# One transpose for the inner block of both heads and sequences, and feed-forward begun among the last pairs

## The chip, the cores and the metric

One core of a Trainium2 (trn2) chip runs one launch of the kernel. The metric is device time in microseconds of that launch. TensorE is written PE, VectorE DVE, ScalarE ACT, GpSimd POOL and SyncE SP in the profile.

## The reference

One pre-norm block over x of 32 sequences x 256 positions x 128 channels, float32:

- `x = x + attention(layernorm(x))`, where `h = silu(x W1 + b1) W2 + b2`, `qkv = h Wg + bg`, 16 heads of 64; a query i may see key j only if `j < i + 64` (causal, with a look-ahead of 64); softmax, product with v, output projection `Wo`, `bo`.
- `x = x + gelu(layernorm(x) w1 + b1) w2 + b2`, with 512 hidden channels.

Of the 128 queries of block 0 of a sequence (0 to 127), only 64 to 127 see any key of 128 to 191, and none sees a later key.

## The kernel before, in words

All of x stays in SBUF (`x_all`). The work goes in 16 groups of two sequences (512 positions, 4 blocks of 128); a group has 8 pairs of heads, so there are 128 pairs. A slot is one sequence of one pair. Products that need float32 precision are three fp32r matmuls of a high and a low part (`split_product`, L192 to L196); the scores are such a product too, while probabilities are transposed and multiplied with v in plain float32.

In pair u of a group, TensorE's queue (`unit`, L618) is written out by hand: scores of both sequences (`scores`, L559), the product with v of pair u-2 (`values`, L600), k and q of pair u+1 (`do`, L514), transposes of pair u-1 (`transposes`, L585), the output product of pair u-3, and the tasks of the pair (`TASKS`, L242: products for v of the next pairs and group, and h of the next group). The other engines' queues stand beside it:

- VectorE: `row_maxima` (L1013) adds the mask to the scores of a slot, writes them to `probs` and keeps the row minimum (the scores are negated); `reciprocals`; low parts of k and q; and `probs_t_out` (L1065).
- ScalarE: exponentials with row sums (L792), high parts of k and q, its half of the copies of transposed probabilities (`probs_t_out`, L827), the result of the product with v (L831), and once a group the output bias (`projection_out`, L837).
- GpSimd: `normalise` (L348), four scalings of a slot's probabilities by the reciprocal sums, and the high and low parts of the result (`values_parts`, L358).

A row of `probs` holds a slot's probabilities, 896 columns: head 0 of block 0 (192 keys), head 1 of block 0 with its windows of 64 in reversed order, then block 1 of both heads (256 keys each). So columns 128 to 255 are head 0's and head 1's keys 128 to 191 for block 0: the inner, shared block. `transposes` sends seven 128x128 transposes a slot into the two score banks of that sequence, `s_ps[b][0]` and `s_ps[b][1]`: three for head 0, the shared one (L593) and three for head 1. ScalarE copies head 0's 384 columns, VectorE head 1's (L1067), and VectorE writes the shared one for both heads (columns 64 to 127) with the other head's half multiplied by zero (L1069, `own_half`). Scores of the next pair but one into the same banks wait for both copies (`pt_ready`).

After the last pair come the leftovers of attention and the feed-forward (16 chunks of 512 positions, one for each group). A step (L749 on TensorE, L943 on ScalarE, L1209 on VectorE, L492 on GpSimd) does, for each quarter k of the hidden channels, the down product of chunk c and the hidden product of chunk c+1, and between them transposes y of chunk c-1 and the normalised inputs of chunk c+2. ScalarE applies gelu to each quarter and casts the first three to the high part, VectorE subtracts for their low parts; GpSimd makes both parts of the fourth (`f_g_parts`, L481). VectorE also takes moments of chunk c+3 (`moments`, L995) and normalises it (`normal_x`, L1005), with the inverse deviation by GpSimd's `pow` (`inverse_deviations`, L339) between them. Moments of chunk 1 are taken in pair 3 of the last group, those of chunk 2 only after its last pair. Stores go out by chunk from SyncE's queue.

```python
for n, j, i in ((0, 1, 1), (1, 0, 1), (1, 0, 0)):
    at = PROBS_OFF[hd][i] + (P * j, (P * (1 - j), WINDOW)[1 - i])[hd]
    last = pe.transpose(s_ps[b][hd][:, SEQ * n + P * i:SEQ * n + P * (i + 1)], own[:, at:at + P], ident[:, :])
last.then_inc(t_done, 1)
```

## Time and profile before

| | |
|---|---|
| three runs | 1175.36, 1177.69 (median), 1178.67 us |
| the profiled execution's own time | 1176.08 us |
| its span, first to last instruction | 1174.3 us |
| mean granted TensorE clock | 0.995 |
| TensorE matmul busy | 1155.2 us (98%), 9624 matmuls |
| ScalarE busy | 1008.5 us (86%) |
| VectorE busy | 911.2 us (78%) |
| GpSimd busy | 839.0 us (71%) |

Times in the profile are microseconds from the start of the span. Matmuls are pipelined: a record's duration runs over into the next one's, so the price of one in a run is the distance between starts. An idle time before an instruction stands in brackets with what ended it.

### The profile page before, as it was taken

To read this page: it belongs to the slowest core of one execution; us is meant where nothing else is said; L and a number is where in the kernel's file an instruction comes from. 1 tells how busy PE (TensorE), PEld (TensorE's weight loads), DVE (VectorE), ACT (ScalarE), POOL (GpSimd) and SP (SyncE) were. 2 spreads that over 40 slices of the span, in tenths; PEclk is the share of its full clock that TensorE was granted. 3 is DMA by queue.
4 is the path that set the end of the run, shared out by engine and by line. 5 is a ranking of instruction groups with operands and counts; after the bars stand their busy time and mean duration, and the time that the engine had idled before them with its cause. 6 is when DMAs were issued, how large, how long until landed. Compare 5 with 4: busy or idle time off the path is not lost.

```text
span 1174.3 us, 32940 instructions
## 1 busy us (share of the span) xinstructions
PE 1155.2 (98%) x9624; PEld 946.5 (81%) x9624; DVE 911.2 (78%) x3638; ACT 1008.5 (86%) x3045; POOL 839.0 (71%) x1468
## 2 busy tenths in 40 slices
PE   8999999999999999999999999999999999998998
PEld 7778888888888888888888888888888888876776
DVE  6777777777777777777777777777778777857996
ACT  6888888888988888988889888889888888876886
POOL 6787867777777768677777777686777777765653
PEclk9999999999999999999999999999999999999999
DMA  6100000000000000000000000000000000000111
GB/s 185 55 1 3 2 0 0 0 0 0 0 0 0 0 0 0 0 0 0 0 0 0 0 0 0 0 0 0 0 0 0 0 0 1 2 1 16 39 36 54
DMA packets 13107, 11.58 MB, mean 10 GB/s; under 512 B 657, under 2 KB 10385, under 8 KB 13073
## 3 DMA queue, kind: packets, MB, share of 16 engines
q1 hardware_dynamic: 13072, 11.16, 3.2%
q8 instruction: 17, 0.28, 0.1%
q14 instruction: 18, 0.14, 0.0%
HBM read 6.96 MB, written 4.19 MB: 10 GB/s over the span
## 4 chain that ended last, share of the span: by engine, by line
PE 89%; DVE 7%; ACT 2%; issue 1%; POOL 1%; DVEq 0%; POOLq 0%; ACTq 0%
PE bank L614 18%; PE bank L582 17%; PE bank L596 14%; PE bank L194 13%; PE bank L195 11%; PE bank L196 11%; DVE xn L1009 3%; PE bank L593 2%; DVE o_lo L991 1%; ACT work L799 1%; DVE stats L997 1%; DVE x_all L1207 1%; PE bank L521 1%; PE bank L547 1%; PE bank L661 0%
## 5 line engine op out<-in xcount | busy, mean ns | idle before, releaser
L354 POOL TENSOR_SCALAR work<-work,inv_sum 128x192 f32<-128x192 f32 (+1 forms) x1024 | 451.6, 461 | 233.0 <-DVE inv_sum L1030 230.4
L799 ACT ACTIVATE work<-work,row_min 128x192 f32<-128x192 f32 (+1 forms) x1024 | 482.1, 473 | 119.7 <-DVE row_min L1021 119.7
L1021 DVE CUSTOM_DVE_ANT_0 work<-bank,mask 128x192 f32<-128x192 f32 (+1 forms) x1024 | 333.4, 387 | 140.2 <-PE bank L582 138.4
L614 PE MATMUL bank<-work,v 128*64 128x256 f32 (+1 forms) x2048 | 222.9, 360 | 1.0 <-ACT work L829 1.0
L596 PE MATMUL bank<-ident,work 128*128 128x128 f32 x1536 | 216.5, 272 | 0.0
L596 PEld LDWEIGHTS bank<-ident,work 128*128 128x128 f32 x1536 | 183.5, 140 | 17.3 <-issue 0.3
L799 ACT ACTIVATION_READ_ACCUMULATOR work<-work,row_min 128x1 f32 x1024 | 194.2, 190 | 0.0
L614 PEld LDWEIGHTS bank<-work,v 128*64 128x64 f32 x2048 | 136.3, 137 | 61.2 <-issue 2.4
L365 POOL TENSOR_TENSOR o_lo<-o_f,o_hi 128x512 fp32r<-128x512 f32 x128 | 165.5, 1293 | 10.7
L582 PE MATMUL bank<-k_hi,q_hi 64*128 64x192 f32 (+1 forms) x1024 | 158.3, 304 | 2.1 <-DVE q_lo L992 0.7
L582 PE MATMUL bank<-k_lo,q_hi 64*128 64x192 f32 (+1 forms) x1024 | 144.3, 276 | 0.0
L992 DVE SCALAR_TENSOR_TENSOR k_lo<-bank,bias,k_hi 128x512 fp32r<-128x512 f32 (+1 forms) x129 | 95.6, 741 | 62.7 <-ACT k_hi L790 62.7
L582 PE MATMUL bank<-k_hi,q_lo 64*128 64x192 f32 (+1 forms) x1024 | 144.1, 276 | 0.0
L1067 DVE COPY work<-bank 128x384 f32<-128x384 f32 x256 | 140.3, 548 | 1.4 <-PE bank L596 1.4
L582 PEld LDWEIGHTS bank<-k_hi,q_hi 64*128 64x128 f32 x1024 | 98.7, 187 | 28.7 <-issue 14.3
L829 ACT COPY work<-bank 128x384 f32<-128x384 f32 x256 | 119.1, 465 | 0.0
L194 PE MATMUL bank<-h_hi,w_hi 128*128 128x512 f32 x254 | 113.3, 446 | 0.0
L195 PE MATMUL bank<-h_lo,w_hi 128*128 128x512 f32 x254 | 100.4, 395 | 0.0
L196 PE MATMUL bank<-h_hi,w_lo 128*128 128x512 f32 x254 | 100.1, 394 | 0.0
L582 PEld LDWEIGHTS bank<-k_lo,q_hi 64*128 64x128 f32 x1024 | 99.2, 188 | 0.0
L582 PEld LDWEIGHTS bank<-k_hi,q_lo 64*128 64x128 f32 x1024 | 98.9, 188 | 0.0
L992 DVE SCALAR_TENSOR_TENSOR q_lo<-bank,bias_q,q_hi 128x512 fp32r<-128x512 f32 (+1 forms) x129 | 95.3, 739 | 0.0
(147 smaller groups left out, 2348.7 us busy)
## 6 DMA issues: line engine op xcount, KB each, us to landing
out<-x_all SPq DMA_DIRECT2D x16, 256.0 KB, 2.3
x_all<-in_wgt SPq DMA_DIRECT2D x2, 448.0 KB, 4.7
x_all<-in_wgt SPq DMA_DIRECT2D x2, 256.0 KB, 4.5
late_raw<-in_wot SPq DMA_DIRECT2D x1, 512.0 KB, 6.2
late_raw<-in_fw SPq DMA_DIRECT2D x2, 256.0 KB, 6.7
x_all<-in_x SPq DMA_DIRECT2D x2, 128.0 KB, 2.3
x_all<-in_x SPq DMA_DIRECT2D x1, 256.0 KB, 6.4
x_all<-in_wgt SPq DMA_DIRECT2D x2, 64.0 KB, 2.0
```

The lines of the kernel that those rows point to most:

```text
L194: eng.matmul(out_ap, w[0], a[0], start=first, stop=False)
L195: eng.matmul(out_ap, w[0], a[1], start=False, stop=False)
L196: return eng.matmul(out_ap, w[1], a[0], start=False, stop=last)
L354: last = pool.tensor_scalar(a, a, inv_sum[:, s % 4, 2 * hd + i:2 * hd + i + 1], 1.0, ALU.mult, ALU.mult)
L365: pool.tensor_tensor(o_lo[:, p % 2, :], o_f32[:, :], o_hi[:, p % 2, :].bitcast(F32), ALU.subtract).then_inc(o_ready, 1)
L582: last = pe.matmul(dst, q[head, queries], own, start=n == 0, stop=n == 2)
L596: last = pe.transpose(s_ps[b][hd][:, SEQ * n + P * i:SEQ * n + P * (i + 1)], own[:, at:at + P], ident[:, :])
L614: last = pe.matmul(dst, v[:, 2 * b + j, head:head + HEAD_DIM], src, start=j == 0, stop=j == 1)
L799: last = act.activation(a, a, ACT.Exp, bias=row_min[:, s % 4, n:n + 1], scale=-1.0, accum_out=row_sum[:, s % 4, n:n + 1])
L992: return dve.scalar_tensor_tensor(out=dst, in0=src, scalar=bias[:, col:col + 1] if isinstance(col, int) else col, in1=hi.bitcast(F32), op0 ...
L1021: last = dve.tensor_tensor_reduce(out=probs[:, s % 4, PROBS_OFF[hd][i]:PROBS_OFF[hd][i] + KEYS[i]], in0=s_ps[s % 2][hd][:, M_OFF[i]:M_OFF[ ...
L1067: dve.tensor_copy(probs_t[:, b, 1, P:], s_ps[b][1][:, P:])
```

## The change

Queries of the second sequence of each group are taken with the two windows of 64 of each block swapped: q's product reads `h` that way, the mask is turned to match, and the output of that sequence comes out with its four windows reversed, which `projection_out` puts right. In block 0 of the second sequence the queries that see keys 128 to 191 are then rows 0 to 63, in the first sequence rows 64 to 127. GpSimd writes the second sequence's part of the shared block, normalised, into the idle rows of the first sequence's, and one transpose serves both.

```diff
+T_OFF = ({(1, 1): P, (0, 0): 2 * P, (0, 1): 3 * P}, {(0, 1): 0, (0, 0): P, (1, 1): 2 * P})
+T_SPAN = ((P, 4 * P), (0, 3 * P))
+T_SHARED = (3 * P, 4 * P)
+PV_TO = (((0, SEQ), (WINDOW, SEQ)), ((0, SEQ), (0, SEQ - WINDOW)))
...
             def normalise(g, s):
                 pool.wait_ge(inv_ready, g + 1)
+                if s % 2:
+                    pool.wait_ge(norm_done, g)
...
+                        scale = inv_sum[:, s % 4, 2 * hd + i:2 * hd + i + 1]
+                        at = PROBS_OFF[hd][i]
+                        if s % 2 and i == 0:
+                            inner = slice(P + hd * WINDOW, P + (hd + 1) * WINDOW)
+                            pool.tensor_scalar(probs[0:WINDOW, s % 4 - 1, inner], probs[0:WINDOW, s % 4, inner],
+                                               scale[0:WINDOW], 1.0, ALU.mult, ALU.mult)
+                            a = probs[:, s % 4, at + hd * WINDOW:at + hd * WINDOW + P]
+                        else:
+                            a = probs[:, s % 4, at:at + KEYS[i]]
+                        last = pool.tensor_scalar(a, a, scale, 1.0, ALU.mult, ALU.mult)
...
+            for half in range(2):
+                last = pool.tensor_scalar(mask_turned[half * WINDOW:(half + 1) * WINDOW, :, :],
+                                          mask[P - WINDOW - half * WINDOW:P - half * WINDOW, :, :], 1.0, 1.0,
+                                          ALU.mult, ALU.mult)
...
+                        split_product(pe, ps[:, seq(0)], w_parts(at), (h_hi[:, seq(0)], h_lo[:, seq(0)]))
+                        split_product(pe, by_half(ps[:, seq(1)]), w_parts(at), (
+                            swapped(h_hi[:, seq(1)]), swapped(h_lo[:, seq(1)]))).then_inc(q_done, 1)
...
+                if b:
+                    pe.transpose(s_ps[1][1][:, slice(*T_SHARED)], probs[:, s % 4 - 1, P:2 * P], ident[:, :])
                 for hd in range(2):
-                    if hd:
-                        pe.transpose(s_ps[b][1][:, 0:P], own[:, P:2 * P], ident[:, :])
-                    for n, j, i in ((0, 1, 1), (1, 0, 1), (1, 0, 0)):
+                    for j, i in ((1, 1), (0, 1), (0, 0)):
...
             def projection_out(it):
                 act.wait_ge(om_done, it + 1)
-                identity(y[:, :], o_ps[:, :], B_O).then_inc(y_ready, 1)
+                identity(y[:, seq(0)], o_ps[:, seq(0)], B_O)
+                identity(by_window(y[:, seq(1)])[:, ::-1, :], by_window(o_ps[:, seq(1)]), B_O).then_inc(y_ready, 1)
...
             def row_maxima(g, s, first):
                 if not (first and s < 4):
-                    dve.wait_ge(t_done, g * 2 - 6)
+                    dve.wait_ge(t_done, g * 2 - 6 + (s + 1) % 2)
...
             def probs_t_out(g, b):
                 dve.wait_ge(t_done, g * 2 + 2)
-                dve.tensor_copy(probs_t[:, b, 1, P:], s_ps[b][1][:, P:])
-                shared = s_ps[b][1][:, PT_FROM:P].rearrange("p (r c) -> p r c", r=1).broadcast_to([P, 2, WINDOW])
-                dve.tensor_tensor(probs_t[:, b, :, PT_FROM:P], shared, own_half[:, :, :],
-                                  ALU.mult).then_inc(pt_ready[1], 1)
+                last = dve.tensor_copy(probs_t[:, 1, slice(*PT_COPIED[b])], s_ps[b][1][:, slice(*T_SPAN[b])])
+                if b:
+                    shared = s_ps[1][1][:, slice(*T_SHARED)].rearrange("p (r c) -> p r c", r=1).broadcast_to([P, 2, P])
+                    last = dve.tensor_tensor(probs_t[:, :, slice(*PT_SHARED)], shared, own_half[:, :, :], ALU.mult)
+                last.then_inc(pt_ready[1], 1)
```

The end of attention and the feed-forward: moments of chunk 2 are taken in pair 6 of the last group (with its inverse deviation on GpSimd), the inputs of chunk 1 are transposed in pair 7. Chunk 0 has banks and tiles of its own (banks 7, 6, 0, 1; high and low parts in `h` and `hs`), so that its hidden products start between the leftovers. GpSimd no longer makes parts of the fourth quarter. The last chunk is finished and stored in two halves.

```diff
-        F_MOMENTS_AT, F_NORMAL_AT = 3, 4
+        F_MOMENTS_AT, F_NORMAL_AT = (3, 6), 4
...
 (TensorE, after the last group)
+            f_hidden(0, 0, 0)
+            pe.wait_ge(f_xnt, 1)
+            f_hidden(0, 0, 1)
             values(end, PAIRS - 2, False)
             out_projection(end, PAIRS - 3, False)
+            for b in range(2):
+                transposes(end, SLOTS - 2 + b, False)
             for hd in range(2):
                 pe.wait_ge(pt_ready[hd], (end + 1) * SLOTS - 1)
+                f_hidden(0, 0, 2 + hd)
+            values(end, PAIRS - 1, False)
             out_projection(end, PAIRS - 2, False)
             for k in range(2):
+                f_down(0, 0, k)
+                pe.wait_ge(f_gelu_done, 3 + k)
                 f_hidden(1, 1, k)
             out_projection(end, PAIRS - 1, False)
+            f_down(0, 0, 2)
+            f_transpose_x(2)
+            f_hidden(1, 1, 2)
+            do(("ty", end, 0), last_ty_ps)
+            f_down(0, 0, 3)
+            f_hidden(1, 1, 3)
+            pe.wait_ge(x1_ready, GROUPS)
...
 (TensorE, step)
+                    if k == 2 and left >= 2:
+                        f_transpose_x(c + 2)
+                    if k == 3:
+                        f_transpose_y(c - 1)
...
 (ScalarE, step)
+                for k in range(HCHUNKS):
+                    if k == 3 and left:
+                        f_y_out(c, odd)
+                    if left:
+                        f_gelu(c + 1, k)
+                    if k == 1 and left >= 2:
+                        f_xnt_out(c + 2, odd)
+                    if left:
+                        f_g_high(c + 1, k)
...
 (VectorE, step: g0, low part of the inputs of c+2, g1, normal_x of c+3, g2, moments of c+4, g3, residual of c-1)
...
 (GpSimd, step)
-                    f_g_parts(c + 1)
+                if left >= 4:
+                    inverse_deviations(c + 3, f_mv, f_rstd_step, f_rstd)
```

## Rows read from the trace of the kernel before

**Rows 1.** The page, chain that ended last, shares of the span by engine.
```profile
PE 89%; DVE 7%; ACT 2%; issue 1%; POOL 1%; DVEq 0%; POOLq 0%; ACTq 0%
```
**Rows 2.** Timeline of TensorE, one pair: start us, us, engine line op.
```profile
639.23 1.73 PE L614 MATMUL bank<-work,v 128*64 128x256 f32 x16
...
641.70 0.40 PE L194 MATMUL bank<-h_hi,w_hi 128*128 128x512 f32 x1
...
642.39 0.49 PE L596 MATMUL bank<-ident,work 128*128 128x128 f32 x3
...
643.84 0.48 PE L194 MATMUL bank<-o_hi,w_hi 128*128 128x512 f32 x1
```
**Rows 3.** Busy time by window, a group and two of its pairs.
```profile
core 0: us, PE busy (x) PEld busy (x) DVE busy (x) ACT busy (x) POOL busy (x), PEclk, DMA share, GB/s
601.34:665.77 64.43, 64.43 (x567) 53.20 (x566) 50.19 (x211) 56.86 (x181) 47.56 (x86) 1.00 0.00 0
637.66:645.16 7.50, 7.50 (x68) 6.09 (x67) 5.42 (x25) 6.57 (x23) 7.33 (x13) 1.00 0.00 0
...
653.01:661.50 8.49, 8.49 (x78) 7.15 (x77) 6.42 (x26) 7.64 (x26) 7.15 (x14) 1.00 0.00 0
```
**Rows 4.** Timelines of ScalarE and TensorE where the 7.50 us pair ends.
```profile
645.41 0.47 ACT L829 COPY work<-bank 128x384 f32<-128x384 f32 x1
...
645.95 0.33 PE L582 MATMUL bank<-k_hi,q_hi 64*128 64x192 f32 x2
```
**Rows 5.** Waits in 300 to 1000 us: us in total, times, longest.
```profile
POOL work L354 <- DVE inv_sum L1030: 158.2, 85, 3.1
```
**Rows 6.** Timelines of TensorE and VectorE, last pair to first regular step.
```profile
1038.72 0.36 PE L582 MATMUL bank<-k_hi,q_hi 64*128 64x192 f32 x2
...
1060.31 2.47 DVE L1009 TENSOR_SCALAR xn<-x_all,mean_var,rstd 128x128 f32<-128x128 f32 x4 [7.28 <-POOL rstd L346]
...
1070.12 0.50 PE L194 MATMUL bank<-o_hi,w_hi 128*128 128x512 f32 x1 [0.24 <-DVE o_lo L991]
```
**Rows 7.** Busy time by window, after attention and two feed-forward steps, columns of rows 3.
```profile
1060.00:1070.00 10.00, 7.01 (x26) 5.20 (x26) 6.66 (x18) 5.41 (x10) 3.48 (x5) 0.83 0.00 1
...
1098.66:1105.49 6.83, 6.73 (x32) 5.21 (x32) 6.53 (x18) 5.57 (x10) 4.08 (x4) 1.00 0.14 38
...
1155.62:1162.07 6.45, 6.45 (x34) 5.29 (x33) 3.66 (x6) 5.58 (x9) 2.19 (x3) 1.00 0.15 43
```
**Rows 8.** Timeline of TensorE, scores and products for v.
```profile
638.33 0.28 PE L582 MATMUL bank<-k_hi,q_lo 64*128 64x256 f32 x2
...
660.00 0.28 PE L194 MATMUL bank<-w_hi,h_hi 128*128 128x256 f32 x1
...
660.71 0.28 PE L194 MATMUL bank<-w_hi,h_hi 128*128 128x256 f32 x1
```
**Rows 9.** The page, costliest groups: busy us, mean ns of one, idle before.
```profile
L354 POOL TENSOR_SCALAR work<-work,inv_sum 128x192 f32<-128x192 f32 (+1 forms) x1024 | 451.6, 461 | 233.0 <-DVE inv_sum L1030 230.4
```
**Rows 10.** Timeline of GpSimd at the start, its longest wait there.
```profile
11.77 0.30 POOL L461 TENSOR_SCALAR x_all<-x_all 128x128 f32<-128x128 f32 x1 [3.06 <-DVE s_lo L991]
```
**Rows 11.** Timelines of VectorE and GpSimd, feed-forward and (609.51) a pair.
```profile
1079.30 1.41 POOL L489 TENSOR_TENSOR o_lo<-v,o_hi 128x512 fp32r<-128x512 f32 x1
...
1079.46 1.33 DVE L1009 TENSOR_SCALAR xn<-x_all,mean_var,rstd 128x128 f32<-128x128 f32 x1
...
609.51 0.32 DVE L1009 TENSOR_SCALAR xn<-x_all,mean_var,rstd 128x128 f32 x1
...
1099.17 2.38 DVE L1009 TENSOR_SCALAR xn<-x_all,mean_var,rstd 128x128 f32 x4
...
1103.60 0.68 DVE L991 TENSOR_TENSOR o_lo<-e,o_hi 128x512 fp32r<-128x512 f32 x1
...
1103.82 1.34 POOL L346 TENSOR_TENSOR rstd<-var_eps,minus_half 128x4 f32<-128x4 f32 x1
```
**Rows 12.** Timelines of TensorE and VectorE at the end.
```profile
1168.84 0.40 PE L196 MATMUL bank<-o_hi,w_lo 128*128 128x512 f32 x1
...
1170.70 0.69 DVE L1207 TENSOR_TENSOR x_all<-bank,x_all 128x512 f32<-128x512 f32 x1 [2.66 <-PE bank L746]
```

More of the change, by code:

```diff
@@ new lines, in f_down, with f_transpose_y @@
+            def f_down(c, odd, k):
+                pe.wait_ge(f_g, c * HCHUNKS + k + 1)
+                last = split_product(pe, down_ps(c, odd)[:, :], w_parts(W_F2 + k * P), parts(c, k), first=k == 0,
+                                     last=k == HCHUNKS - 1)
+                if k == HCHUNKS - 1:
+                    last.then_inc(f_m2, 1)
+            def f_transpose_y(c):
+                pe.wait_ge(f_y, c + 1)
+                if not first_chunk(c):
+                    pe.wait_ge(f_out, c)
+                for b in range(BLOCKS):
+                    last = pe.transpose(f_yt_ps[:, b * P:(b + 1) * P], y[:, b * P:(b + 1) * P], ident[:, :])
+                last.then_inc(f_ty, 1)
```

371 lines of the change are left out of this document (195 added, 176 removed).

## Prediction

> **What bounds the kernel now.** I read first the chain of work that ended last: TensorE is 89% of it [rows 1], so a TensorE instruction taken out is worth its pitch (start to start) unless a wait fills its place. Then one pair of heads on TensorE's timeline, for pitches: fourteen transposes of probabilities run from 642.39 to 643.84 us, 0.104 each, and the three 512-column matmuls of one q product from 641.70 to 642.39, 0.23 each [rows 2]. Then what else ends near the same moment. The pair that starts at 637.66 lasts 7.50 us, one with two v products 8.49, eight in a row 64.43 [rows 3]. ScalarE's chain in the 7.50 us pair (exponentials, then the copies) ends at 645.88, and the scores that wait for that copy start at 645.95 [rows 4]: there ScalarE is as late as TensorE. GpSimd waited 158.2 us for reciprocal sums in 700 us of the loop [rows 5], so it has room. Last the end: VectorE waits 7.28 us for one `rstd` after attention [rows 6]; the granted clock falls there to 0.83 over ten microseconds [rows 7], a mean of its levels of 1.2 and 2.4 GHz, after TensorE had stood still. A feed-forward step takes 6.83 us with VectorE busy in 6.53 of them, but 6.45 near the end, where VectorE is busy 3.66 and TensorE never pauses [rows 7]: VectorE sets the middle steps.
>
> **Attention, per pair.** Transposes fall from 14 to 13: -0.104 us on TensorE. The q product becomes six 256-column matmuls, three of them reading `h` with its windows swapped. Six such matmuls of v start within 660.00 to 660.71, 0.71 us [rows 8], against 0.69 for the three wide ones: I take 0, bound +0.02. No row shows the swapped read over 128 rows. Nearest are the scores, whose second head reads its windows in reversed order: both heads' 256-column matmuls together last 0.28 us, as one of v does [rows 8]. I take 0; the upper bound is a read at half rate, the second rival. The products with v keep their columns.
>
> GpSimd gains two 64x64 scalings and a wait for its own last result. A scaling of 192 or 256 columns takes 461 ns [rows 9]; a small one at least 0.12 (by its columns), at most 0.46. I take 0.35 each, mostly fixed cost, 0.8 us with the wait; bounds 0.3 and 1.1. Behind it queue the other normalised rows, the value parts and, in TensorE, the transposes a pair later. 158.2 us over 700/8.05 = 87 pairs is 1.8 us of waiting a pair, which hides 0.8; without that cover it would delay every transpose by 0.8. VectorE splits the shared block once instead of twice: off the path, 0. ScalarE writes the output bias in two pieces in one long pair of eight: 0. The turned mask is two GpSimd copies of 896 columns, four scalings' worth each at most, 0.9 to 3.7 us in all, where GpSimd waits 3.06 us at the start [rows 10]: 0, bound +0.6.
>
> What ScalarE takes back: its copy is 0.07 us ahead of the scores in a 7.50 us pair, so that pair cannot get shorter and saves nothing. A pair with one v product lies 0.71 under 8.49, at 7.78, and has about 0.3 us left; the rest have more. So seven of eight keep 0.104: fourteen loop groups x 7, and 11 of the 15 other pairs before the last (the last group lacks some tasks, so its pairs are short): 109 x 0.104 = **-11.3 us**. Bounds: only the four pairs of a group above 8 us keep it, 64 x 0.104 = -6.7, or all 127, -13.2.
>
> **From the last pair to the first regular step.** Now 1038.72 to 1070.12, 31.4 us [rows 6]. The new order by pitches: scores 2.2 with their ScalarE wait, which stays; three products with v at 1.7 [rows 2], 5.1; input and output transposes, three sets of four, 1.5; probability transposes of two pairs, 26 x 0.104, 2.7; four output products, 0.7 and 0.1 for the change of operation, 3.2; eight hidden and four down products at 0.7, 8.4. Sum 23.1, and 0.9 for waits: the moments moved to the last pair but one (bn_stats, bn_aggr and, on GpSimd, `rstd`, over a microsecond on each engine) come ahead of q's low part and of a normalising there, 0.3 and 0.3, and 0.3 elsewhere. 24.0: **-7.4 us**. The 7.28 us wait goes, as the inputs of chunks 1 and 2 are normalised among the last pairs; late next is the last pair's own normalising, covered by hidden products and values. Bounds: -4 (ten handovers 0.3 worse) and -8.5.
>
> **Feed-forward steps.** GpSimd's two passes over the fourth chunk leave; ScalarE gets a cast and VectorE a subtraction, 0.6 to 0.7 us each. ScalarE: 5.57 [rows 7] + 0.6 = 6.2 us of a step. VectorE: a normalising scale took 1.33 us while a GpSimd pass of 1.41 us ran; alone it takes 0.32, and four take 2.38 now [rows 11], about 1.1 without GpSimd's passes: 6.53 + 0.65 - 1.3 = 5.9 us. Both are under 6.45, so TensorE sets the step. From 1070.12 to the last matmul's end at 1169.07 (its start 1168.84 and a pitch of 0.23) is 98.95 us [rows 6, 12]. New: 13 steps of 6.45, one of 6.0 without input transposes, four last down products and an output transpose 3.2, and 0.8 of waiting, as chunk 13's residual stands behind the last subtraction: 93.9. **-5.0 us**; bounds +2 (third rival) and -5.8. Here a rule meets a row. GpSimd's `pow` of 1.34 us ran beside a VectorE subtraction of two SBUF operands, which kept its 0.68 us [rows 11]; I go by that. The Trainium skill (SBUF — State Buffer, Who interferes with whom) lets such a pair exclude each other, the later blocked for the whole instruction; by it the sum would be the third rival's.
>
> **End.** From 1169.07 to the last residual's end at 1171.39 is 2.3 us [rows 12]. In halves: bias, transposes and residual about half each, 1.3, and the second half 0.35 behind: 1.65. The last store is half as large, 0 to 0.3. **-0.7 us**, bounds -0.3 and -1.0.
>
> **Sum.** -11.3 - 7.4 - 5.0 - 0.7 = -24.4 against the profiled execution's own 1176.08 us: 1151.7. The median of the three runs, 1177.69, is 1.6 above that execution, their spread 3.3; I say 1152.
>
> **Rivals.** First: ScalarE's chain takes the saving back in every pair under 8 us. For it: the 0.07 us [rows 4]. Against: those pairs have 0.3 left. 6.7 in place of 11.3: 1157. Chance 0.16.
>
> Second, on the other side: the swapped read of `h` runs at half rate. Three matmuls of 256 columns cost 0.12 more each, 0.35 a pair, 0.35 x 127 = 45 us on TensorE: 1197. It decides from 24.4/127 = 0.19 us a pair. For it: no row shows this read. Against: the scores' reversed one is free. Chance 0.05.
>
> Third: VectorE still sets the feed-forward step, blocked by `pow`: 5.9 + 1.34 = 7.2 us, 13 x 0.8 = 10 us more than forecast, 1162; blocked for half of it, 1156. For it: the 1.33 us [rows 11]. Against: the 0.68. Chance 0.10.
>
> Fourth: the end of attention waits as long in its new order, its handovers late by up to 0.7 us each: nothing of 7.4 is gained, 1159. For it: ScalarE's table load for gelu and three engines taking turns; against: each hand-over has half a microsecond in my layout. Chance 0.07. That the shared block isn't dropped after all: the diff leaves 13 transposes, no chance given.
>
> **How the numbers follow.** The forecast has 0.62, with 1148.5 to 1156 as its own range. All lower bounds together give 1176.1 - 13.2 - 8.5 - 5.8 - 1.0 = 1147.6; the range, 1147 to 1160, holds the forecast, the first and fourth rival and half of the third, and leaves out the second. About 0.3% is what a measurement of this kernel can tell from no change, 1174 to 1181; only a mild case of the second reaches it. Faster 0.95, same 0.015, slower 0.035.
>
> **What would show it.** Right: 1664 probability transposes (13 x 128) in place of 1792; the 7.50 us pair unchanged, others 0.10 shorter, eight pairs 0.7 under 64.43; no VectorE wait above 2 us after attention and a granted clock of 1.00 there; steps of 6.45 to 6.5 us. Wrong: a q product over 0.75 us, eight pairs over 64.2, GpSimd without waits in the loop, or steps over 6.6 us with VectorE busy throughout.

## The result, and the profile after

The changed kernel takes 1156.32 us (median of four runs, 1153.74 to 1156.72); the kernel before, run beside it on the same chip, 1177.57. The ratio is 0.9824, with a 95% interval of 0.981 to 0.9838: faster by 1.8%. The profiled execution has a span of 1152.0 us against 1174.3 before, and TensorE is 97% of the chain that ended last, where it was 89% [rows 1]:

```profile
PE 97%; ACT 2%; DVE 1%; POOL 0%; issue 0%; DVEq 0%; POOLq 0%
```

TensorE's timeline in a pair of the loop, to be laid beside [rows 2]. Columns: start us, us, engine, line, operation:

```profile
612.39 0.28 PE L213 MATMUL bank<-h_hi,w_hi 128*128 128x256 f32 x1
...
613.10 0.82 PE L647 MATMUL bank<-ident,work 128*128 128x128 f32 x6
613.76 0.27 PE L643 MATMUL bank<-ident,work 128*128 128x128 f32 x1
613.87 0.82 PE L647 MATMUL bank<-ident,work 128*128 128x128 f32 x6
614.44 0.48 PE L213 MATMUL bank<-o_hi,w_hi 128*128 128x512 f32 x1
```

Thirteen transposes take 1.34 us, from 613.10 to 614.44, where fourteen took 1.45; the page counts 1536 of L647 and 128 of L643, 1664 in all. The q product, six 256-column matmuls from 612.39 to 613.10, takes 0.71.

Busy time by window: a group, the pair before the late copy (the 7.50 us pair of before), ten microseconds after attention, and a feed-forward step, as in [rows 3, 7]:

```profile
core 0: us, PE busy (x) PEld busy (x) DVE busy (x) ACT busy (x) POOL busy (x), PEclk, DMA share, GB/s
601.34:665.27 63.93, 63.93 (x587) 53.91 (x585) 49.76 (x201) 57.24 (x182) 51.20 (x103) 1.00 0.00 0
632.50:639.91 7.41, 7.41 (x70) 6.18 (x70) 5.33 (x24) 6.56 (x23) 7.33 (x14) 1.00 0.00 0
1060.00:1070.00 10.00, 10.00 (x51) 8.20 (x50) 9.71 (x34) 9.47 (x16) 2.51 (x4) 1.00 0.09 26
1089.63:1096.08 6.45, 6.45 (x34) 5.29 (x33) 5.86 (x19) 6.10 (x11) 1.45 (x3) 1.00 0.14 41
```

A group fell from 64.43 to 63.93 us. The stop after attention is gone: TensorE is busy all the time and the granted clock is 1.00, where it was 0.83. A step is 6.45 us, with VectorE busy in 5.86. The four normalising scales of a step, 2.38 us on VectorE beside a GpSimd pass before [rows 11], take 1.11 without one:

```profile
1085.00 1.11 DVE L1096 TENSOR_SCALAR xn<-x_all,mean_var,rstd 128x128 f32 x4
```

In the kernel before, the chain that ended last runs over VectorE (and its issue) alone from 1076 to 1106 us, and 31% of it are these scales; so there VectorE set the step, as the prediction read it. The critical view of that stretch:

```profile
by line: DVE xn L1009 31.1%; DVE o_lo L991 20.9%; issue 14.5%; DVE x_all L1207 11.1%; DVE stats L997 9.1%; DVE xnt_lo L991 4.0%; DVE s_lo L991 3.7%; DVE mean_var L1002 3.7%; DVEq L997 1.8%; DVEq L286 0.6%; DVEq L1000 0.3%
```

The marks at which I cut the span are starts on TensorE: first scores, each group's first scores, scores of the last pair, first regular step (1053.77), end of the last down product (its last start, 1147.77, and a pitch of 0.12):

```profile
15.45 0.36 PE L633 MATMUL bank<-k_hi,q_hi 64*128 64x192 f32 x2 [0.75 <-DVE q_lo L1079]
...
1030.80 0.36 PE L633 MATMUL bank<-k_hi,q_hi 64*128 64x192 f32 x2 [0.16 <-DVE work L1154]
...
1032.10 0.36 PE L633 MATMUL bank<-k_hi,q_hi 64*128 64x192 f32 x2 [0.35 <-ACT work L911]
...
1053.77 0.40 PE L213 MATMUL bank<-o_hi,w_hi 128*128 128x512 f32 x1
...
1146.72 0.63 PE L696 MATMUL bank<-ident,y 128*128 128x128 f32 x4 [0.72 <-DVE x_all L1171]
...
1147.77 0.28 PE L215 MATMUL bank<-o_hi,w_lo 128*128 128x256 f32 x1
```

| stretch | before, us | after, us | change | forecast |
|---|---|---|---|---|
| start to the first scores | 14.69 | 15.45 | +0.76 | 0 |
| first group | 66.86 | 65.52 | -1.34 | first and last together -1.1 |
| fourteen groups of the loop | 902.11 | 894.79 | -7.32 | -10.2 |
| last group, to its last pair | 55.06 | 55.04 | -0.02 | |
| last pair to the first regular step | 31.40 | 22.97 | -8.43 | -7.4 |
| steps, to the last down product | 98.95 | 94.12 | -4.83 | -5.0 |
| end | 5.23 | 4.11 | -1.12 | -0.7 |
| span | 1174.3 | 1152.0 | -22.3 | -24.4 |

One of these lines is partly chance. The granted clock in the first group, before and then after:

```profile
core 0: us, PE busy (x) PEld busy (x) DVE busy (x) ACT busy (x) POOL busy (x), PEclk, DMA share, GB/s
15.00:30.00 15.00, 12.23 (x98) 10.71 (x94) 9.92 (x51) 12.72 (x40) 12.44 (x20) 0.89 0.40 109
30.00:45.00 15.00, 14.03 (x118) 11.21 (x119) 11.13 (x47) 12.31 (x41) 11.00 (x18) 0.89 0.38 106
```

```profile
15.00:30.00 15.00, 12.13 (x101) 11.04 (x102) 9.49 (x49) 12.03 (x39) 12.61 (x21) 0.89 0.41 113
30.00:45.00 15.00, 13.37 (x128) 10.88 (x127) 12.47 (x51) 13.81 (x45) 13.29 (x26) 1.00 0.37 107
```

TensorE waits much here (it is busy in 12 to 14 of 15 us), and the clock falls for parts of it. 0.89 over 15 us is 15 x 0.11 x 2 = 3.3 us at 1.2 GHz, a loss of up to 1.65 us of 2.4 GHz work. The profiled execution of after had one such stretch and not two; its mean clock was 0.999 and its time 1153.74, the three others had 0.997 and 1156.2 to 1156.7. Where in the group the clock is low seems to matter more than for how long: in the traces of the runs below, a first group in which it was low only before 31 us takes 65.4 to 65.5 us (65.43 with the attention of before), and one in which it was low after 31 us takes 66.9 to 71.0. So the 1.34 us of the first group are the clock's, the new attention gained nothing there, and the medians' difference, 21.25 us, is the better measure of the change than the 22.3 of the two traces.

### The profile page after: what moved, and what is told of

The parts are those of the page before. It is cut to its first block, busy times and chain, and to the rows that moved or that the text cites. A ratio compares the mean times of both kernels' runs of the same rounds, so it can differ in the third digit from the quotient of the medians.

```text
span 1152.0 us, 33626 instructions
## 1 busy us (share of the span) xinstructions
PE 1139.6 (99%) x9889; PEld 958.4 (83%) x9889; DVE 898.9 (78%) x3527; ACT 1023.2 (89%) x3078; POOL 861.1 (75%) x1694
## 4 chain that ended last, share of the span: by engine, by line
PE 97%; ACT 2%; DVE 1%; POOL 0%; issue 0%; DVEq 0%; POOLq 0%
PE bank L664 18%; PE bank L633 18%; PE bank L213 16%; PE bank L647 14%; PE bank L214 13%; PE bank L215 13%; PE bank L643 1%; ACT work L881 1%; PE bank L568 1%; PE bank L598 1%; PE bank L672 1%; PE bank L696 1%; PE bank L776 0%; POOL w_lo L494 0%; DVE z L1291 0%
## 5 line engine op out<-in xcount | busy, mean ns | idle before, releaser
L407 POOL TENSOR_SCALAR work<-work,inv_sum 128x256 f32<-128x256 f32 (+2 forms) x1024 | 438.7, 443 | 158.9 <-DVE inv_sum L1117 156.9
L1108 DVE CUSTOM_DVE_ANT_0 work<-bank,mask 128x192 f32<-128x192 f32 (+1 forms) x512 | 169.6, 387 | 128.7 <-PE bank L633 125.4
L647 PE MATMUL bank<-ident,work 128*128 128x128 f32 x1536 | 202.5, 272 | 0.0
L647 PEld LDWEIGHTS bank<-ident,work 128*128 128x128 f32 x1536 | 175.0, 140 | 0.1
L1108 DVE CUSTOM_DVE_ANT_0 work<-bank,mask_turned 128x192 f32<-128x192 f32 (+1 forms) x512 | 168.6, 385 | 0.0
L213 PE MATMUL bank<-h_hi,w_hi 128*128 128x512 f32 x382 | 134.8, 353 | 0.0
L1154 DVE COPY work<-bank 128x384 f32<-128x384 f32 x256 | 129.5, 546 | 1.3 <-PE bank L647 1.3
L214 PE MATMUL bank<-h_lo,w_hi 128*128 128x512 f32 x382 | 122.2, 320 | 0.0
L215 PE MATMUL bank<-h_hi,w_lo 128*128 128x512 f32 x382 | 122.1, 320 | 0.0
L213 PEld LDWEIGHTS bank<-h_hi,w_hi 128*128 128x128 f32 x382 | 71.6, 188 | 41.1 <-issue 30.6
```

What stands on the lines that cost most here:

```text
L213: eng.matmul(out_ap, w[0], a[0], start=first, stop=False)
L214: eng.matmul(out_ap, w[0], a[1], start=False, stop=False)
L215: return eng.matmul(out_ap, w[1], a[0], start=False, stop=last)
L407: last = pool.tensor_scalar(a, a, scale, 1.0, ALU.mult, ALU.mult)
L647: last = pe.transpose(s_ps[b][hd][:, to:to + P], own[:, at:at + P], ident[:, :])
L1108: last = dve.tensor_tensor_reduce(out=probs[:, s % 4, PROBS_OFF[hd][i]:PROBS_OFF[hd][i] + KEYS[i]], in0=s_ps[s % 2][hd][:, M_OFF[i]:M_OFF[ ...
```

## The experiments

Each time below has a ratio to the kernel before, run beside it (medians of 1175.7 to 1177.4 us); stretches and pairs are from the traces.

**The two halves alone.** First the end of attention and the feed-forward of after with the attention of before; then the other way round.

```diff
 (tail_only: transposes, normalise, q, masks, copies, projection_out as before)
-                if b:
-                    pe.transpose(s_ps[1][1][:, slice(*T_SHARED)], probs[:, s % 4 - 1, P:2 * P], ident[:, :])
...
 (attention_only: steps, leftovers, last chunk as before)
-        F_MOMENTS_AT, F_NORMAL_AT = (3, 6), 4
+        F_MOMENTS_AT, F_NORMAL_AT = 3, 4
```

> The attention of before (14 probability transposes a pair, q in three wide matmuls, no turned mask) with the new end of attention, feed-forward and last chunk. Theory, each part is worth what it measured in the whole change: last pair to first regular step 31.4 to 23.0 us, steps 98.95 to 94.1, end 5.2 to 4.1, so 14.4 us less, about 1163; start of scores back at 14.7 us (the +0.76 belongs to the turned mask); group 64.43 us. Rival, the moments of chunk 2 in pair 6 of the last group cost it about 0.5 us that the saved transposes hid: the stretch from the last group's start to its last scores is then 55.6 us, not 55.06.

> The new attention (13 transposes a pair, q split and swapped, turned mask) with the end of attention and feed-forward of before. Theory: 7.9 us less than before, about 1169.7; group 63.93 us; first scores at 15.45 us; last pair to first regular step 31.2 (two times 0.1 us of transposes less). By the prediction's term it would be 11.3 less, 1166.3. Rival, the last group gains what the others do (0.5 us) when the moments of chunk 2 are not in its pair 6: then 54.55 us from its start to its last scores, and 8.4 us less in all.

Tail alone: 1160.9 us, ratio 0.9877 (0.9857 to 0.9897), 14.8 us less. First scores at 14.81, fourteen groups 902.12, last pair (1037.66) to first regular step (1060.60) 22.94, steps 94.14, end 4.06. Attention alone: 1169.78 us, ratio 0.9952 (0.9939 to 0.9964), 6.0 us less. First scores at 15.23, fourteen groups 894.62, last pair to first step 30.98, steps 99.08. The two gains, 14.8 and 6.0, sum to 20.8, and the whole has 21.25: the halves are independent. The expectation of 7.9 for attention was too high, since it held the clock's share of the first group; here that group has the clock at 0.89 for one stretch, after 31 us, and takes 66.95 us, no less than before. Tail alone has its low clock before 31 us and takes 65.43.

In the last group both the theory and its rival are partly right: the tail alone makes it 55.31 us (0.25 longer, its pair 6 7.79 in place of 7.50), attention alone 54.93 (0.13 shorter). The moments in pair 6 cost 0.1 to 0.25 us, but the transposes were worth little there anyway.

**The q product in one piece.**

```diff
-                    if kind == "k":
-                        split_product(pe, ps[:, :], w_parts(at), (h_hi[:, :], h_lo[:, :])).then_inc(k_done, 1)
-                    else:
-                        split_product(pe, ps[:, seq(0)], w_parts(at), (h_hi[:, seq(0)], h_lo[:, seq(0)]))
-                        split_product(pe, by_half(ps[:, seq(1)]), w_parts(at), (
-                            swapped(h_hi[:, seq(1)]), swapped(h_lo[:, seq(1)]))).then_inc(q_done, 1)
+                    split_product(pe, ps[:, :], w_parts(at), (h_hi[:, :], h_lo[:, :])).then_inc(
+                        q_done if kind == "q" else k_done, 1)
```

> The changed kernel with q's product as three matmuls of 512 columns and no swap (so the second sequence's queries meet the wrong rows of the mask; the amount of work is the same). If the split and the swapped read are what keeps a pair's saving at 0.07 to 0.09 us in place of 0.104, the q product falls from 0.71 to 0.69 us or less and the time by 2 to 3 us, to 1154, a group from 63.93 to 63.75. Rival, the missing part is lost in waits between the engines: the pairs stay as they are within 0.01 us and the time within 0.7 us of 1156.3. A swapped read at half rate would show as 0.35 us a pair, 45 us.

1154.01 us, ratio 0.9805 (0.9786 to 0.9823). **One transpose more.**

```diff
-                if b:
+                for _ in range(2 * b):
                     pe.transpose(s_ps[1][1][:, slice(*T_SHARED)], probs[:, s % 4 - 1, P:2 * P], ident[:, :])
```

> The changed kernel with the shared transpose made twice into the same place, so 14 transposes a pair again and nothing else. Theory, a transpose is worth its pitch of 0.103 us where ScalarE has spare time and nothing in the pair that ScalarE bounds: a group 63.93 to 64.65 us, the two pairs around the copy that is late together 15.28 to 15.38 at most, the time 10 to 11 us above 1156.3. Rival, the pitch within the run is 0.103 but each pair gives some of it back in a handover: group 64.43, 7.5 to 8 us more.

1166.33 us (1164.86 to 1170.31), ratio 0.9911 (0.9891 to 0.9932): 10.0 us above the changed kernel. **ScalarE's copies shorter.**

```diff
+                n = 0 if isinstance(g, int) and g < SLOTS else P
-                act.copy(probs_t[:, 0, slice(*PT_COPIED[b])], s_ps[b][0][:, slice(*T_SPAN[b])]).then_inc(pt_ready[0], 1)
+                act.copy(probs_t[:, 0, PT_COPIED[b][0] + n:PT_COPIED[b][1]],
+                         s_ps[b][0][:, T_SPAN[b][0] + n:T_SPAN[b][1]]).then_inc(pt_ready[0], 1)
```

> The changed kernel with ScalarE's two copies of transposed probabilities 128 columns shorter from the second group on (256 of 384 columns; the products with v then read stale values there, the work of the other engines is the same). In the changed kernel the scores at the start of pair 6 of a group take 0.893 us to the second sequence's and 0.882 to the product with v, where the other pairs take 0.79 and 0.78. If ScalarE's chain through pair 5 bounds them, both fall to about 0.79 and a group from 63.93 to 63.73; the last group, with three such pairs, gains up to 0.5; 3 to 3.5 us in all, 1153. Rival, another engine (GpSimd's normalising, VectorE's copy) is as late: the two stay at 0.89 and 0.88 and the time within 0.7 us of 1156.3.

1152.73 us, ratio 0.9802 (0.9779 to 0.9825). All of these are read in one table: time on TensorE from one mark of a pair to the next, by starts, each the mean over the fourteen groups of the loop, summed over the eight pairs of a group (us):

| part of the pair | before | after | q whole | two shared | short copy |
|---|---|---|---|---|---|
| scores, sequence 0 | 6.35 | 6.45 | 6.45 | 6.35 | 6.36 |
| scores, sequence 1 | 6.35 | 6.37 | 6.38 | 6.37 | 6.28 |
| product with v | 13.37 | 13.37 | 13.37 | 13.36 | 13.36 |
| k product | 6.40 | 6.40 | 6.40 | 6.40 | 6.39 |
| q product | 5.57 | 5.70 | 5.57 | 5.71 | 5.70 |
| probability transposes | 11.57 | 10.70 | 10.69 | 11.57 | 10.70 |
| output product | 6.22 | 6.29 | 6.25 | 6.29 | 6.32 |
| tasks of the pair | 8.61 | 8.63 | 8.64 | 8.64 | 8.62 |
| group | 64.44 | 63.91 | 63.75 | 64.68 | 63.73 |

From before to after, a group's 0.52 us is: transposes -0.86 (0.108 each), q product +0.13 (0.016 a pair), scores of sequence 0 +0.11, output product +0.07, the rest +0.03. Making q whole takes back its 0.13 and nothing else of size; its rival, that the missing part lies in waits, falls. This run takes away the split and the swap together. Of the two it is mostly the split: six 256-column matmuls for v, which swap nothing, take 0.703 us up to the next such product (28 times in the loop), against 0.696 for q's three wide ones and 0.713 for its six. A second shared transpose gives back 0.86, and the 0.11 in the scores goes: 0.76 a group, as the theory had it.

That 0.11 is in pair 6 alone. ScalarE's and TensorE's timelines there, in the changed kernel:

```profile
640.28 0.47 ACT L911 COPY work<-bank 128x384 f32<-128x384 f32 x1
```

```profile
640.80 0.35 PE L633 MATMUL bank<-k_hi,q_hi 64*128 64x192 f32 x2
```

The copy ends at 640.75 and the scores that wait for it start at 640.80; with the copies 128 columns shorter:

```profile
640.32 0.36 ACT L912 COPY work<-bank 128x256 f32<-128x256 f32 x1
```

```profile
640.73 0.28 PE L633 MATMUL bank<-k_hi,q_lo 64*128 64x256 f32 x2
640.85 0.25 PE L633 MATMUL bank<-k_hi,q_hi 64*128 64x192 f32 x2
```

Here the second sequence's scores follow the first's at 0.12 us, and pair 6 takes 7.68 us in place of 7.87; the other pairs keep their lengths within 0.01. Last group 54.57 in place of 55.04. ScalarE's chain is the bound at this one place of a group, and at several in the last group. The rival, another engine as late, falls.

**The start without the turned mask.**

```diff
-            for half in range(2):
-                last = pool.tensor_scalar(mask_turned[half * WINDOW:(half + 1) * WINDOW, :, :],
-                                          mask[P - WINDOW - half * WINDOW:P - half * WINDOW, :, :], 1.0, 1.0,
-                                          ALU.mult, ALU.mult)
...
-            return (mask_turned if b else mask)[:, hd, M_OFF[i]:M_OFF[i] + KEYS[i]]
+            return mask[:, hd, M_OFF[i]:M_OFF[i] + KEYS[i]]
```

> The changed kernel without the two GpSimd copies that make the turned mask (both sequences then take the plain one, which is the wrong one for the second; the work is the same). In the changed kernel VectorE's 256-column operation of two SBUF operands at 9.17 us took 1.09 us beside such a copy, 0.43 before the change. Theory, the copies hold it up: without them it takes 0.43 and the first scores start at 14.7 to 14.8 us in place of 15.45. Rival, the start is late by itself (longer memsets, arrival of data): first scores at 15.2 or later and only the operation shorter.

1155.87 us, ratio 0.9825 (0.9806 to 0.9845): in the whole time no difference from the changed kernel shows, so the start is read by itself. GpSimd's and VectorE's timelines in the changed kernel, then VectorE's and TensorE's without the copies:

```profile
9.05 2.01 POOL L520 TENSOR_SCALAR mask_turned<-mask 64x896 f32<-64x896 f32 x2 [0.16 <-POOL w_hi L491]
```

```profile
9.17 1.09 DVE L1291 SCALAR_TENSOR_TENSOR z<-e,z 128x256 f32<-128x256 f32 x1 [0.16 <-DVE z L1284]
```

```profile
9.41 0.43 DVE L1285 SCALAR_TENSOR_TENSOR z<-e,z 128x256 f32<-128x256 f32 x1 [0.15 <-DVE z L1278]
```

```profile
15.12 0.35 PE L627 MATMUL bank<-k_hi,q_hi 64*128 64x192 f32 x2 [0.75 <-DVE q_lo L1073]
```

VectorE's operation takes 1.09 us beside a GpSimd copy and 0.43 without one. From its start to the first scores it is 6.28 us in the changed kernel (9.17 to 15.45) and 5.71 without the copies (9.41 to 15.12), as it was in the kernel before (8.98 to 14.69): 0.57 us is theirs. The first scores still came at 15.12 and not at 14.8, because this execution reached that operation 0.24 later; so both the theory and its rival hold a part, and of the 0.76 about 0.2 was what came ahead of it. That agrees with the Trainium skill (SBUF — State Buffer, Who interferes with whom): a VectorE instruction with two SBUF inputs contends with a GpSimd one that reads SBUF. Which of the two loses goes by who is first. In the trace with shorter copies VectorE's operation began at 8.96 us and the mask copies at 8.97: it kept its 0.43, the two copies took 2.28 us in place of 2.01, and VectorE's next such operation, begun during a copy, took 1.14.

**Moments of chunk 2 late again.**

```diff
-                if u == F_MOMENTS_AT[1] and last:
-                    dve.wait_ge(f_xn, 1)
-                    moments(2, 1, f_stats, f_mv)
...
+            dve.wait_ge(f_xn, 1)
+            moments(2, 1, f_stats, f_mv)
             normal_x(2, 1, f_rstd, f_xn)
...
+            inverse_deviations(1, f_mv, f_rstd_step, f_rstd)
             values_parts(GROUPS * PAIRS - 2, PAIRS - 2)
```

> The changed kernel with the moments of chunk 2 back behind the last pair (and the inverse deviation on GpSimd there), all else in the new order. Theory, taking them early is what removed the wait: VectorE stands again for over 2 us on GpSimd's result, its copies of the last pair's transposes come late behind it, and the stretch from the last pair to the first regular step grows from 22.97 us to 25 or more, with the clock below 1.00; about 1158 to 1161. Rival, the new order of TensorE's work covers it (eight hidden products ahead of the inputs of chunk 2): the stretch grows by under 0.5 us, and the last group becomes 0.2 to 0.3 us shorter, so the time stays within 0.5 us of 1156.3.

1163.08 us, ratio 0.9875 (0.9853 to 0.9897). VectorE, TensorE and the busy time by window after the last pair:

```profile
1042.40 0.38 DVE L1090 BATCH_NORM_AGGREGATE mean_var<-stats 128x2 f32<-128x6 f32 x4
1045.44 2.48 DVE L1097 TENSOR_SCALAR xn<-x_all,mean_var,rstd 128x128 f32<-128x128 f32 x4 [2.66 <-POOL rstd L389]
```

```profile
1049.84 0.80 PE L213 MATMUL bank<-xnt_hi,w_hi 128*128 128x512 f32 x1 [3.24 <-DVE work L1155]
```

```profile
1050.00:1060.00 10.00, 10.00 (x40) 6.79 (x41) 3.29 (x6) 4.17 (x8) 3.07 (x3) 0.71 0.00 0
```

VectorE waits 2.66 us for GpSimd, then normalises for 2.48, and its copies of the last transposes stand behind both; TensorE stands for 3.24 us, and then works for ten microseconds at a mean clock of 0.71. Last pair to first step: 29.21 us in place of 22.97. The rival falls, and the theory had the size too small, as it left out most of what the clock takes (10 x 0.29 = 2.9 us). So of the 8.43 us gained at this place some 6 come from moving one set of moments by a pair and a half. The other 2 are what is left by subtraction, and go with the new order of TensorE's work; no run takes that order back by itself.

**The fourth quarter back on GpSimd in the steps.**

```diff
 (GpSimd, step)
+                if left and not first_chunk(c):
+                    f_g_parts(c + 1)
 (ScalarE, step)
-                    if left:
+                    if left and k < HCHUNKS - 1:
                         f_g_high(c + 1, k)
 (VectorE, step)
-                if left:
-                    f_g_out(c + 1, 3)
```

> The changed kernel with both passes over the fourth quarter of chunks 2 to 15 back on GpSimd, all else in the new order. Theory, these passes slow VectorE's operations on SBUF operands and with them the step: normalising scales back at over 2 us for four, VectorE 6.4 to 6.6 us busy of a step, steps of 6.7 to 6.8 us where moments are taken, about 3 to 4 us in all. Rival, VectorE was late only by the old order of its queue: VectorE does one subtraction less (0.66 us), steps stay at 6.45 us and the time within 0.7 us of 1156.3.

1163.14 us, ratio 0.9881 (0.9864 to 0.9897). GpSimd, VectorE, TensorE, and a step's busy time:

```profile
1087.95 0.64 POOL L552 TENSOR_SCALAR o_hi<-v 128x512 fp32r<-128x512 f32 x1
1088.68 1.28 POOL L555 TENSOR_TENSOR o_lo<-v,o_hi 128x512 fp32r<-128x512 f32 x1
```

```profile
1089.25 1.26 DVE L1102 TENSOR_TENSOR o_lo<-e,o_hi 128x512 fp32r<-128x512 f32 x1
```

```profile
1090.01 0.50 PE L214 MATMUL bank<-o_hi,w_hi 128*128 128x512 f32 x1 [0.33 <-POOL o_lo L555]
```

```profile
1090.01:1097.08 7.07, 6.74 (x33) 5.32 (x33) 5.93 (x18) 5.69 (x10) 3.13 (x4) 1.00 0.13 37
```

A step is 7.07 us, longer than either forecast, and not for the reason that I gave: VectorE is busy in 5.93 of it. TensorE waits for GpSimd's own result. Its two passes take 2.0 us one behind the other (1087.95 to 1089.96), ScalarE's and VectorE's 1.3 (0.62 and 0.69), and the new order asks for them sooner. GpSimd's passes do slow VectorE (a subtraction of 1.26 us beside one, 0.69 alone), but that isn't what ended the wait. Both my theory and its rival fall for this kernel: in the new order the passes cost by their latency, 0.6 us a step. It doesn't show what set the 6.83 us of before, as the order of VectorE's queue differs: there the scales ran beside a pass and took 2.38 us, here they run behind it and take 1.11.

**Towards a better one.** Three kernels lend one of ScalarE's blocks to VectorE, or mend the start and the end.

```diff
 (copy_lent: head 0's last block of sequence 0 goes to head 1's bank)
+                    if b == 0 and hd:
+                        at = PROBS_OFF[0][1]
+                        last = pe.transpose(s_ps[0][1][:, 0:P], own[:, at:at + P], ident[:, :])
...
+                if not b:
+                    last = dve.tensor_copy(probs_t[:, 0, 6 * P:7 * P], s_ps[0][1][:, 0:P])
...
 (better: mask zeroed and drawn first; moments at the end of pair 6; chunk 14 into the other bank)
+            return f_xt_ps if late_chunk(c) else f_yt_ps
...
-                if b == 0:
-                    pe.wait_ge(f_out, c)
+                pe.wait_ge(f_out, c - 1 + b)
...
+                if u == PAIRS - 2 and last:
+                    dve.wait_ge(f_xn, 1)
+                    moments(2, 1, f_stats, f_mv)
```

> The changed kernel with one of head 0's three transposed blocks of the first sequence put into head 1's bank, so that ScalarE copies 256 columns there and VectorE one block of 128 more; the result is unchanged. Taking 128 columns from both of ScalarE's copies made pair 6 of a group 0.20 us shorter; this takes them from one. Theory, ScalarE's chain is what is late and VectorE has over a microsecond to spare in a pair: pair 6 falls by about 0.10 us, from 7.87 to 7.77, the last group by 0.2, 1.6 us in all, 1154.7. Rival, VectorE's copies come late by the 0.25 us of the extra one and hold the scores in every short pair: groups of 64.0 or more, no gain or 1 to 3 us lost.

> The changed kernel with three places mended: the mask is zeroed and drawn before the first inverse deviations, and turned behind them; the moments of chunk 2 stand at the end of pair 6 of the last group (GpSimd's part in pair 7); the outputs of chunk 14 are transposed into the bank of the inputs, so that they need not wait for the residual of chunk 13. Theory: first scores at 14.8 us in place of 15.45 (0.6 less), last group 54.9 in place of 55.04, steps 93.4 in place of 94.1: 1.5 us less, about 1154.8. Rival: GpSimd's drawing of the mask now delays the first inverse deviation (its wait there was 2.66 us, the drawing takes 2.2), so the start gains nothing, and the 0.72 us of waiting at chunk 14 comes back as a wait for y or for the fourth low part: within 0.3 us of 1156.3.

> The last two kernels together. Theory, their savings add, 3.1 us under 1156.3, 1153.2. Rival, in the last group the moments on VectorE and its extra copies meet, and 0.3 to 0.5 us of it is lost there, 1153.6.

The lent block: 1153.32 us, ratio 0.9796 (0.9781 to 0.9811). Pair 6 takes 7.76 us in place of 7.87, fourteen groups 892.82; VectorE's copies don't come late. Last group 55.01 in place of 55.04, less than expected.

The three mendings: 1156.01 us, ratio 0.9823 (0.9809 to 0.9837), no better than the changed kernel, and the trace shows one gain and one loss. The wait at chunk 14 is gone and the steps take 93.22 us, 0.9 less. But moving the moments to the end of pair 6 pushed GpSimd's inverse deviation ahead of its work for the last pair:

```profile
1039.14 0.19 POOL L394 TENSOR_SCALAR var_eps<-mean_var 128x4 f32<-128x4 f32 x1
1039.42 1.02 POOL L397 TENSOR_TENSOR rstd<-var_eps,minus_half 128x4 f32<-128x4 f32 x1
```

```profile
1040.60 1.73 PE L673 MATMUL bank<-work,v 128*64 128x256 f32 x16 [0.46 <-ACT work L919]
1042.66 0.50 PE L213 MATMUL bank<-o_hi,w_hi 128*128 128x512 f32 x1 [0.32 <-POOL o_lo L425]
...
1044.90 0.33 PE L652 MATMUL bank<-ident,work 128*128 128x128 f32 x1 [0.62 <-POOL work L415]
```

Three waits, 1.4 us, where the changed kernel had none (the last kernel below, with the moments in pair 6 again, has none either); last pair to first step is 24.76 us in place of 22.97. At the start the mask was drawn in time, but its turned copies met another VectorE operation, and the first scores came at 15.20:

```profile
6.43 2.00 POOL L501 TENSOR_SCALAR mask_turned<-mask 64x896 f32<-64x896 f32 x2 [0.18 <-POOL rstd L496]
```

```profile
6.29 1.23 DVE L1281 TENSOR_SCALAR xn<-x_all,mean_var,rstd 128x128 f32<-128x128 f32 x2
7.42 0.41 DVE L1086 TENSOR_TENSOR xnt_lo<-bank,xnt_hi 128x256 fp32r<-128x256 f32 x1
```

The two normalising scales, 0.60 us in the changed kernel, take 1.23 beside the first copy, though each reads one SBUF operand of size (the first began 0.14 us ahead of the copy and kept its 0.34, the second began 0.12 behind it and took 0.97, to just behind the copy's end); the subtraction that reads a bank keeps its 0.41 beside the second. Both kernels together: 1155.19 us, ratio 0.9814 (0.98 to 0.9827); last pair to first step 24.61, the same loss, so its expectation missed by it.

The last kernel keeps what gained: the lent block, chunk 14's bank, the moments left in pair 6. The mask is turned by ScalarE, in four pieces.

```diff
-            for half in range(2):
-                last = pool.tensor_scalar(mask_turned[half * WINDOW:(half + 1) * WINDOW, :, :],
...
+            def turn_mask(half, hd):
+                return act.copy(mask_turned[half * WINDOW:(half + 1) * WINDOW, hd, :],
+                                mask[P - WINDOW - half * WINDOW:P - half * WINDOW, hd, :])
...
+                if b == 0:
+                    act.wait_ge(mask_drawn, 1)
+                    turn_mask(0, 0)
```

> The changed kernel with head 0's block lent to VectorE, the outputs of chunk 14 in the inputs' bank, the moments of chunk 2 left in pair 6, and the mask turned by ScalarE in four pieces of 448 columns in its gaps at the start. Theory: first scores at 14.8 us in place of 15.45 (0.6 less), 2.0 us less in the loop, 0.4 less between the last pair and the first regular step, 0.9 less in the steps: 3.9 us, about 1152.4 by the changed kernel's 1156.3. Rival: ScalarE's pieces push its weights and first exponentials 0.6 us back, and the start gains nothing: 1153.

1151.94 us (1150.4 to 1154.86), ratio 0.9797 (0.9782 to 0.9811). ScalarE at the start, and TensorE at its first scores and at chunk 14:

```profile
10.32 0.56 ACT L1023 COPY mask_turned<-mask 64x448 f32<-64x448 f32 x1
```

```profile
14.98 0.36 PE L633 MATMUL bank<-k_hi,q_hi 64*128 64x192 f32 x2 [0.75 <-DVE q_lo L1096]
...
1143.02 0.60 PE L700 MATMUL bank<-ident,y 128*128 128x128 f32 x4
```

From VectorE's operation on two SBUF operands (9.28) to the first scores it is 5.70 us, as without the copies; fourteen groups 892.88, last pair to first step 22.57, steps 93.22 without a wait. The expectation was 1152.4 us. The span is 1148.5, 3.5 under that of the changed kernel, at a mean clock of 0.997 against 0.999. By the ratios to the kernel before, 0.9797 against 0.9824, it is 0.3% faster than the changed kernel; the two were not timed side by side and their intervals just overlap, so what carries this is the traces, stretch by stretch.

## Why the prediction was right, and where it wasn't

It forecast 1152 us, in a range of 1147 to 1160; measured are 1156.3. Sign and order of size were right, and so were the causes it named; the attention term of the sum was mis-sized, and the turned mask cost where nothing was counted. The measured time lies 0.3 us beyond 1148.5 to 1156, the forecast's own range, and close to the 1157 of the first rival, whose mechanism isn't what happened. Against the kernel before the gain is 21.25 us where 24.4 were forecast. Attention and the start fell short by 4.8 us, and 1.5 us of that was made up by the stretch behind the last pair and the end, which gained more than forecast: that part of the agreement is luck. The last 1.2 us of the distance is in the time of before: 1177.57 us, where 1152 + 24.4 is 1176.4.

**Attention, -11.3.** Measured -8.7 in the traces (all groups, without the start), of which 1.34 is the clock's in the first group, so -7.3. This is the term that failed, by 4.0 us: 2.9 in the loop and 1.1 outside it. It came out nearer to the lower bound of 6.7 than to the forecast. In the loop it had fourteen groups x 7 x 0.104 = 10.2 us; measured are 7.32. By the table: the transposes were worth a little more, 0.108; the q product, taken at 0 with a bound of +0.02, cost 0.016 a pair, 1.8 us in the loop (making it whole gives these back, so this is shown, for split and swap together); ScalarE took back one pair's saving in eight, 0.107 a group, as forecast (shown by the shorter copies); the output product is 0.07 a group longer, 0.9 us in the loop, for which no run gives the cause; 0.04 of it goes when q is whole, and it stays with two shared transposes, so it isn't the missing transpose. Then the pairs outside the loop, 11 x 0.104 = 1.1: the last group gave 0.02 (0.13 in attention alone, without the moments in pair 6) and the first nothing that isn't the clock's. The prediction let 4 of these 15 pairs lose their saving. In the last group pairs 0, 1 and 3 became 0.06 to 0.13 us shorter and pairs 4 to 6 0.05 to 0.11 longer; with the shorter copies the group takes 54.57 us, so part of that is ScalarE's.

**The turned mask at the start, 0 with a bound of +0.6.** Measured +0.76, 0.57 of it by the copies. The step that failed is that work in a wait of GpSimd's costs nothing: I asked only who waits for GpSimd, not who works beside it. One of its own rows warned, VectorE's 1.33 us beside a GpSimd pass [rows 11].

**GpSimd, +0.8 us a pair, hidden.** Hidden it was. Its busy time in a group rose from 47.56 to 51.20, 0.46 a pair; the small scalings take 0.31 us and replace part of larger ones. Its waits for reciprocal sums in 300 to 1000 us fell from 158.2 to 113.4 and 8.4:

```profile
POOL work L407 <- DVE inv_sum L1117: 113.4, 66, 2.5
POOL work L402 <- DVE inv_sum L1117: 8.4, 32, 0.3
```

**Last pair to first step, -7.4.** Measured -8.43, almost the bound of -8.5. The 23.1 us of work, which holds ScalarE's wait of 0.35 us in the scores, was right (22.97); the 0.9 us added for other waits was not there. The cause given, that the wait for `rstd` goes because the moments come early, is shown by the run that moved them back.

**Steps, -5.0.** Measured -4.83, with steps of 6.45 us and a wait of 0.72 (forecast 0.8) for chunk 13's residual, which the last kernel removes. VectorE's share was forecast at 5.9 and is 5.86, ScalarE's at 6.2 and is 6.10, and the scales, forecast at 1.1, take 1.11. What the run with GpSimd's passes adds is that in the new order they would have cost by their latency, which the prediction didn't consider.

**End, -0.7.** Measured -1.12, beyond the bound of -1.0 by 0.1.

**Rivals.** ScalarE takes all short pairs' saving: it takes one in eight, pairs 1 and 4 became 0.09 and 0.06 us shorter. The swapped read at half rate: the q product is 0.016 longer, not 0.35. The end of attention as late as before: 22.97 us. The 7.50 us pair, forecast as unchanged, shows as 7.41, with the 0.1 taken back at the start of the next.

VectorE blocked in the steps by `pow`: the steps are 6.45 us, so it isn't. But the row that the prediction set against the rule of the Trainium skill (SBUF — State Buffer, Who interferes with whom), by which the instruction issued first has the port and the other is blocked, didn't speak against it. In that row VectorE's subtraction began 0.22 us ahead of `pow` and kept its 0.68 us, and it was `pow` that grew, to 1.34 us [rows 11]; in the loop, beside no such subtraction, it takes 1.02 (the first line, from the kernel before). What speaks against the rival are the steps of the changed kernel (the other two lines), where `pow` comes first:

```profile
603.45 1.02 POOL L346 TENSOR_TENSOR rstd<-var_eps,minus_half 128x4 f32<-128x4 f32 x1
```

```profile
1088.73 1.01 POOL L389 TENSOR_TENSOR rstd<-var_eps,minus_half 128x4 f32<-128x4 f32 x1
```

```profile
1089.12 0.68 DVE L1078 TENSOR_TENSOR o_lo<-z,o_hi 128x512 fp32r<-128x512 f32 x1
```

The subtraction of two SBUF operands begins 0.39 us behind a `pow` that still has 0.62 to run, and neither is longer for it. For this instruction of 4 columns the measurement differs from the rule, and the rival was rightly priced low, for a reason that its row didn't give. At the start, with copies of 896 columns, the rule held.

## What to carry to other kernels

When work is moved into another engine's idle time, look at what runs beside it as well as at who waits for it; a GpSimd copy in an idle stretch made a VectorE operation on the path 2.5 times as long. When instructions are taken from the bounding engine, find for every kind of pair how far the next engine is behind it, and count the irregular groups at the ends by themselves. A piece of work that starts a chain over several engines (moments, inverse deviation, scaling) is worth moving ahead even of busy pairs, but past each queue one at a time: half a pair later it cost 1.8 us here, and behind the last pair 6.2.

## What the runs showed of the hardware

- VectorE beside GpSimd: 0.43 to 1.09 us (256 columns, two SBUF operands), 0.69 to 1.26 (512 columns, two SBUF operands), 0.60 to 1.23 (two scales of 128 columns, one SBUF operand and columns of factors). One operation reading a bank kept its time (0.41). At the start whoever began first kept its time: VectorE's 0.43 where it began 0.01 us ahead of the copies, which took 2.28 us in place of 2.01; and 0.34 for a scale begun 0.14 ahead of a copy, against 0.97 for the next, begun behind it.
- GpSimd's `pow` of 128 x 4 takes 1.01 to 1.02 us, and 1.34 where a VectorE subtraction of two SBUF operands (0.68 us) began 0.22 us ahead of it. Such a subtraction that began 0.39 us behind a `pow` took its 0.68.
- ScalarE did the same copies of the mask in 0.56 us for 64 x 448, with nothing lost on VectorE.
- Split fp32r matmuls: six of 256 columns took 0.713 us in the mean of 112 pairs where three of 512 took 0.696. Three of the six read windows of 64 swapped; six for v that swap nothing took 0.703, so the swapped read costs 0.01 us a product at most.
- The granted clock fell in the first group of every profiled execution, between 15 and 45 us, where TensorE waited much: a mean of 0.89 over one stretch of 15 us in four of the changed kernels, 0.77 or twice 0.89 in most others, 0.89 and 0.77 in the one with two shared transposes; the changed kernel took 1153.7 us at a mean clock of 0.999 and 1156.2 to 1156.7 at 0.997. A difference of 2 us between two traces of this kernel can be that alone, so stretches are compared and not spans.
